# Copies of transposed MLP rows on ScalarE for two sequences, and new orders of the steps on four engines

**Trace summary.** One profiled execution on the slowest core, in us unless ns is written; L12 is line 12 of the kernel. 1 busy time (PEld: TensorE's weight loads), 2 busy tenths in 40 slices (PEclk: granted clock), 3 DMA queues, 4 the chain that ended last, 5 costly groups with the idle time before them and its releaser, 6 DMA issues.

```text
span 724.7 us, 8187 instructions
## 1 busy us (share of the span) xinstructions
PE 480.6 (66%) x2770; PEld 263.8 (36%) x2770; DVE 468.2 (65%) x1099; ACT 344.1 (47%) x516; POOL 191.3 (26%) x230
## 2 busy tenths in 40 slices
PE   1222027226855759768968677869578688898996
PEld 1222025112233433233654522436545511145575
DVE  2789799999898884688768768785439401046102
ACT  2985226524430358934404599523015399942210
POOL 1121442323475510316425112342360000003000
PEclk9999999655987788998997799979879679999999
DMA  9990600130012000000012000000100000000001
GB/s 349 416 312 35 238 5 1 46 128 1 0 17 73 15 2 0 2 1 1 0 48 69 2 1 0 1 1 0 36 9 1 2 0 1 1 1 1 0 1 58
DMA packets 23951, 34.01 MB, mean 47 GB/s; under 512 B 8545, under 2 KB 20442, under 8 KB 23650
## 3 DMA queue, kind: packets, MB, share of 16 engines
q1 hardware_dynamic: 23864, 33.43, 13.5%
q10 hardware_dynamic: 42, 0.01, 0.0%
HBM read 31.29 MB, written 2.15 MB: 46 GB/s over the span
## 4 chain that ended last, share of the span: by engine, by line
PE 43%; DVE 23%; ACT 11%; issue 7%; POOL 4%; SPq 1%; DMA 0%; PEldq 0%; DVEq 0%; ACTq 0%; POOLq 0%
PE banks L1614 8%; PE banks L1602 8%; PE banks L1457 6%; ACT b_arena L1799 5%; PE banks L1536 5%; PE banks L963 3%; PE banks L1524 3%; ACT a_arena L1799 2%; PE banks L1446 2%; PE banks L1583 2%; PE banks L1436 2%; PE banks L982 1%; PE banks L852 1%; DVE b_arena L1622 1%; DVE b_arena L1023 1%
## 5 line engine op out<-in xcount | busy, mean ns | idle before, releaser
L1799 ACT ACTIVATE b_arena<-banks 128x1024 f32<-128x1024 f32 x96 | 93.9, 1039 | 3.7 <-PE banks L1524 3.6
L828 ACT ACTIVATE junk<-a_arena 128x256 bf16<-128x256 f32 (+1 forms) x48 | 27.2, 571 | 88.3 <-DVE a_arena L1001 58.7
L1524 PE MATMUL banks<-b_arena 64*128 64x512 f16 x192 | 39.1, 415 | 23.0 <-ACT b_arena L1799 14.7
L1536 PE MATMUL banks<-b_arena 128*32 128x512 f32 x384 | 52.2, 622 | 1.2 <-DVE b_arena L1725 1.2
L852 PE MATMUL banks<-ident_bf,a_arena 128*128 128x128 bf16 x120 | 16.0, 281 | 44.4 <-DVE a_arena L1023 44.4
L1614 PE MATMUL banks<-W,b_arena 128*128 128x256 f32 x192 | 43.8, 380 | 0.1
L1602 PE MATMUL banks<-b_arena,W 128*128 128x512 f32 x96 | 43.0, 594 | 1.2 <-DVE b_arena L1633 1.2
L963 PE MATMUL banks<-a_arena 128*128 128x512 bf16 x96 | 34.1, 485 | 9.2 <-DVE a_arena L1180 5.5
L1457 PE MATMUL banks<-W,b_arena 128*128 128x512 f32 (+1 forms) x96 | 37.8, 551 | 3.4 <-DVE b_arena L1633 3.4
L1799 ACT ACTIVATE a_arena<-banks 128x1024 f32<-128x1024 f32 x32 | 33.3, 1040 | 12.2 <-PE banks L1524 9.6
L1614 PEld LDWEIGHTS banks<-W,b_arena 128*128 128x128 f32 x192 | 36.1, 190 | 7.2 <-issue 2.6
(11 more groups left out here) (363 smaller groups left out, 1259.0 us busy)
## 6 DMA issues: line engine op xcount, KB each, us to landing
big<-in_L_cond_wa SPq DMA_DIRECT2D x6, 1536.0 KB, 20.2
a_arena<-params_scratch SPq DMA_DIRECT2D x3, 768.0 KB, 5.0
W<-in_L_cond_wm SPq DMA_DIRECT2D x1, 2048.0 KB, 16.2
W<-in_L_cond_W SPq DMA_DIRECT2D x2, 1024.0 KB, 7.8
a_arena<-in_L_cond_wa SPq DMA_DIRECT2D x1, 1792.0 KB, 7.2
a_arena<-in_L_cond_wa SPq DMA_DIRECT2D x1, 1536.0 KB, 12.7
a_arena<-in_x SPq DMA_DIRECT2D x3, 512.0 KB, 3.9
b_arena<-in_L_cond_Wc SPq DMA_DIRECT2D x1, 1536.0 KB
```

Of the source, the lines that this page charges most:

```text
L828: return act.activation(junk[:, t * D:t * D + src.shape[-1]], src, ACT.Square, scale=width ** -0.5, accum_out=to)
L1524: last = pe.matmul(pair(job)[:, e, :], Kst[rows, GH // 2 * g + p, k * P:(k + 1) * P], Qst[rows, GH // 2 * g + p, :], start=True, stop=True)
L1536: last = pe.matmul(values_bank[2 * DH * j:2 * DH * (j + 1), :], Va[:, 2 * kp + a, GH * g + j, :], Pr[:, n % 2, 2 * a + j // 2, j % 2, :], ...
L1799: act.activation(Pr[:, n % 2, j, :, :], pair(job), ACT.Exp).then_inc(l1.freed(job), 1)
```

**Timings so far.**

- time, median of 3 runs: 724.95 us (723.68 to 728.82)
- profiled execution, its own time: 726.46 us
- its span, first to last instruction: 724.7 us
- mean granted TensorE clock: 0.888
- TensorE matmul busy: 480.6 us (66%)
- VectorE busy: 468.2 us (65%)
- ScalarE busy: 344.1 us (47%)
- GpSimd busy: 191.3 us (26%)

**Reference program.**

```python
def _bitlinear(x, w, nw):
    xn = x * rsqrt(mean(square(x), -1) + 1e-08) * nw
    xq = act_quant(xn)      # 127 steps of the row's largest magnitude
    wq = weight_quant(w)    # -1, 0 or 1, times mean(abs(w))
    return xq @ wq.T

# layer 0, for each sequence
mx = layernorm(x) * (1 + sc_msa) + s_msa
i = _bitlinear(mx, wi, ni)
f = sigmoid(_bitlinear(mx, wf, nf))
i = silu(i) * (1 - f)
o = hgrn_scan(i, f)                          # along the 512 rows
g = _bitlinear(mx, wg, ng)
o = rmsnorm(o, gn) * silu(g)
x = x + g_msa * _bitlinear(o, wo, no_)
mlp_in = layernorm(x) * (1 + sc_mlp) + s_mlp
gate, y = split(_bitlinear(mlp_in, wm1, nm1), 2)     # 256 -> 2 x 1024
x = x + g_mlp * _bitlinear(silu(gate) * y, wm2, nm2) # 1024 -> 256

# layer 1, for each sequence: modulated attention with 16 heads of 16, then a gelu MLP 256 -> 1024 -> 256
q, k, v = (xm @ W + b for W, b in ((Wq, bq), (Wk, bk), (Wv, bv)))
x = x + g_msa * (attention(q / 16, k, v) @ Wo + bo)
x = x + g_mlp * (gelu(xm2 @ W1 + b1) @ W2 + b2)
```

**Change tried.** For the first pass of each lane through layer 0 (`first(b)`, sequences 0 and 1), the four copies `take_hT` are issued by ScalarE, as an activation with Copy, in place of VectorE; the passes of sequences 2 and 3 keep them on VectorE. On ScalarE a copy stands ahead of the mean square of tile t, and the last two at the end. All four order strings are new. A digit 2 in VectorE's string is a step of the third stream; its first only starts the generator, and the next three round one piece of the late weights each. The strings are cut here to their first lines.

```diff
 ORDER = {
-    "tensor": "0001000100101000000001111010111011100111111100000011111100000000000201111001101121211011021000110100"
...
-    "vector": "0000110111010101010101201010010100100000210101010101011001000111121010111200001001001010010010101010"
...
-    "scalar": "0000111100102000011100100001111211110000201111100002000111100011100101100111011011001001110111111110"
...
-    "pool": "0000101111010001101011000011110000011010101010110011011201010000100011111011210111100010100000000000"
...
+    "tensor": "0001000001010010010110010001111111011111001120000001111211000000001111201101110101100011100110211100"
...
+    "vector": "0202002110111012010101010101001000001010100101010101010110101000111211011102000010001010112101010101"
...
+    "scalar": "0002011211002001002011100111000011110110001111010000011110011001011111000101110001110001010011010101"
...
+    "pool": "0000111011010001110011001010110000011011100011011010011010101102011010001101101111000110000000000001"
...
 }
@@ -1145,7 +1145,7 @@
                 for t in range(T):
                     yield
                     yield from hidden_vector(v, t, b)
-                    if t >= 2:
+                    if t >= 2 and not first(b):
                         yield
                         take_hT(v, t - 2, b)
                     if t >= 1:
@@ -1155,14 +1155,16 @@
                         yield
                         gated(v, seq, t - 2, b)
 
-                yield
-                take_hT(v, T - 2, b)
+                if not first(b):
+                    yield
+                    take_hT(v, T - 2, b)
                 yield
                 yield from quantise_hidden(v, seq, T - 1, b)
                 yield
                 gated(v, seq, T - 2, b)
-                yield
-                take_hT(v, T - 1, b)
+                if not first(b):
+                    yield
+                    take_hT(v, T - 1, b)
                 yield
                 gated(v, seq, T - 1, b)
                 assert seq.count == DVE_L0, seq.count
@@ -1196,10 +1198,15 @@
                 v.tensor_scalar(uh, uh, col[4], ROUND32, ALU.mult, ALU.add).then_inc(roundh_set, 1)
                 seq.did(v.tensor_scalar(col[10], col[2], WM["wm2"], None, ALU.mult))
 
-            def take_hT(v, t, b):
+            def take_hT(engine, t, b):
                 job = f"hT{t}"
-                l0.wait_filled(v, job, b)
-                v.tensor_copy(qT[:, 2 * (t % 2), :, :].rearrange("p c l -> p (c l)"), half_int(job)).then_inc(l0.freed(job), 1)
+                l0.wait_filled(engine, job, b)
+                to = qT[:, 2 * (t % 2), :, :].rearrange("p c l -> p (c l)")
+                if engine is nc.scalar:
+                    last = engine.activation(to, half_int(job), ACT.Copy)
+                else:
+                    last = engine.tensor_copy(to, half_int(job))
+                last.then_inc(l0.freed(job), 1)
 
             def gated(v, seq, t, b):
 
@@ -1280,6 +1287,9 @@
                 act.wait_ge(dqm_set, b + 1)
                 yield from tanh_gates(act, 0, b)
                 for t in range(T):
+                    if t >= 2 and first(b):
+                        yield
+                        take_hT(act, t - 2, b)
                     yield
                     for s in "ab":
                         l0.wait_read(act, f"u{t}{s}", b)
@@ -1292,6 +1302,10 @@
                     if t < T - 1:
                         yield
                         yield from tanh_gates(act, t + 1, b)
+                if first(b):
+                    for t in range(T - 2, T):
+                        yield
+                        take_hT(act, t, b)
 
             def tanh_gates(act, t, b):
                 hid = Z[:, t % 2, :, :].rearrange("p c l -> p (c l)")
```

More of the change, by code:

```diff
@@ L627 @@
-    "scalar": "0000111100102000011100100001111211110000201111100002000111100011100101100111011011001001110111111110"
-              "0010101101011101000101110000111111011111110000000000011100111011000011001010111110000110000111110000"
-              "1110000111101111111111000011110000001000001010111111101000110010101101010101101110101111010101010101"
-              "01010101010101101010000100001111100111000000",
-    "pool": "0000101111010001101011000011110000011010101010110011011201010000100011111011210111100010100000000000"
-            "110000000000000000000000001110001010000000000000000000001100000000000000011100001101100",
+    "tensor": "0001000001010010010110010001111111011111001120000001111211000000001111201101110101100011100110211100"
+              "0100111010010101111111111110010011111000110110100000111001001101101111110011111111111111101111000110"
+              "0111111111111000000000010100101011001110000100110110110010111111111111000011101000110100000010001100"
+              "1111111010111111111111100100110011111111111111111100001000111100000100011101101100100001101101111000"
+              "1010010010010011110000100110110110101011101011000111000100110101110011110101011101111010110011110101"
+              "0101110011010100100101101000000000100001111110110010010110110101000000010",
@@ new lines @@
+    "vector": "0202002110111012010101010101001000001010100101010101010110101000111211011102000010001010112101010101"
+              "0101110110101000010000101010111110101012110110001110110101010100110101001001110101010101010100100012"
+              "1112010101010101010100101010210101010110101111100100010111111110001001100100000000000000000100000010"
+              "0000000010000001011110000001010010100000101000000000000000000000000000000000000000000000000000101111"
+              "0010001011011010111001110100000000000000000000001000000000001000000010001001001010100000010111000100"
+              "1000000000000000000000000000000000000000000001001011001001001000101001001001011110111011011111101111"
+              "000001100000011001",
@@ new lines @@
+    "scalar": "0002011211002001002011100111000011110110001111010000011110011001011111000101110001110001010011010101"
+              "1111110100011100100111110000111111000011111101111100000000000101101101110000000111101111010001100101"
+              "1110100100111000011111011111111111000001000000001101111011000100011100010101011101010101010101010111"
+              "01010111101101101101010110000100000011111111000000001",
+    "pool": "0000111011010001110011001010110000011011100011011010011010101102011010001101101111000110000000000001"
+            "1000000000000000000000000111100001000000000000110000021000000000000000000110000011011001",
```

**Outcome.** New time over old: 0.9894, so faster.

The kernel after takes 717.59 us (median of 4 runs, 716.97 to 722.35), against 726.7 us for the kernel before in the same comparison (723.68 to 728.82): ratio 0.9894, 95% interval 0.9867 to 0.9921. The ratio is the comparison's own estimate and not the quotient of the two medians, which is 0.9875. By the ratio the change gains 7.7 us (5.7 to 9.7), by the medians 9.1. The kernel before took 724.95 us as the median of its first three runs, on which the prediction was built, and 726.7 as the median of four. The profiled execution took 718.03 us, with a span of 716.2 us and a mean granted TensorE clock of 0.895, against 0.888 before. VectorE is busy 464.0 us, 4.2 less, and ScalarE 351.9 us, 7.8 more. So the eight copies went where the diff says.

A forecast was written before the change was run, and what follows sets the result against it. VectorE was taken to set the time where the change acts, TensorE to bound later stages. Terms 5.4 - 1.4 + 2.5 + 1 = 7.5 us gained on 724.95 us gave 717.5 us, range 708 to 727.

The forecast's parts named there:

- the copies: First pass through layer 0: eight copies leave VectorE, shedding 8 x 0.68 = 5.4 us, less 1.4 us paid again.
- drawing the rounding of the late weights forward: VectorE's roundings, 3 x 1.28 us, move among the layer's first steps; about 2.5 us leave the path.
- the rest of the reordering: Remaining new order: 1 us gained, as a guess, since later stages are bound by TensorE.
- The 1.4 us to be paid again: Each copy on ScalarE is 0.35 us longer; 2.8 us at most is paid again, half counted.
- VectorE has room: From 84.29 to 90.78 us the chain runs over GpSimd and issue, so VectorE can take the second rounding piece soon after.
- later stages are bound by TensorE: At 600 to 700 us TensorE is busy 43.73 and 45.90 of 50 us; VectorE's order gives nothing there.
- The strongest way to slower: Copies hold back ScalarE's tanh, 4 us; second layer's order fits worse, 6 us; half the gain: 731 us; slower, chance 0.09.

**Why the prediction came out at the right time, by the wrong sum.**

The forecast was 717.5 us and the kernel takes 717.59. That the two agree to 0.1 us is luck. The forecast was a gain of 7.5 us on 724.95, and the kernel before then came out at 726.7 in the comparison; the gain measured is 7.7 us by the ratio and 9.1 by the medians. The sum behind the forecast was 5.4 - 1.4 us for the copies, 2.5 us for drawing the rounding of the late weights forward, and 1 us for the rest of the reordering. Only the first part is borne out, and the misses of the others made up for one another.

**The copies: right in size.** Moving eight copies from VectorE, which sets the time in the first 230 us, to ScalarE was forecast to gain 4.0 us. With that move alone, and every other step in its old order, the kernel took 722.42 us against 726.38, ratio 0.9945, a gain of 4.0 us (2.4 to 5.5 by the interval). The parts of the term were off. VectorE's busy time fell by 4.15 us in place of 5.4. The 1.4 us to be paid again for the longer copy (1.02 us against 0.68) was not paid with the old order: TensorE's product behind the copies waited 0.3 us for them, against 2.0 us with VectorE. With the new order of the whole change it waited 2.9 us. The stretch itself became 6.2 us shorter in the trace, of which 4.3 were left at the end of the same execution.

**The rounding: wrong.** The step "there, from 84.29 to 90.78, the chain runs over GpSimd and issue, so VectorE has room. About 2.5 us leave the path" failed. Drawing the rounding forward, with nothing else changed, gave 727.84 us against 726.38, ratio 1.0017 (0.9999 to 1.0035). The first piece does not land in that gap but at 80.5 us, between the statistics of the first layer norm and the step that uses them. It puts its 1.17 us on the chain, and GpSimd's first long step starts 0.9 us later (85.22 us in place of 84.29). The second piece does land in the gap, and the GpSimd step beside it takes 3.32 us in place of 2.35, on the chain. So "VectorE has room" was true of VectorE's time and not of the path: the two pieces cost 1.9 us there, against the 2.4 us of rounding that leaves the chain later. The third stood on the chain again at 96.3 us in that run, 2.23 us long; in the whole change it took 1.28 us and was off the chain.

**The rest of the reordering: far too small, and for the wrong reason.** It was put at 1 us, as a guess, on the ground that "later stages are bound by TensorE", "where an order of VectorE gives nothing". All four engines were reordered, TensorE too. With the copies moved and the new order only in the last stretch (from about 517 us on, layer 1 of sequences 2 and 3), the ratio was 0.9886; with the new order from about 228 us on, it was 0.9842; with the copies alone, 0.9945. So by the ratios the new order is worth about 4.3 us in the last stretch and 3.2 us in the middle one. The traces agree: the middle stretch takes 286.5 to 289.5 us in the five with the old order there and 283.8 to 286.3 in the three with the new one. In the last stretch it removed no idle time in sum: TensorE sat 40.0 us either way, and its 882 matmuls took 161.4 us in place of 167.2 at a granted clock of 0.93 in place of 0.89. "Bound by TensorE" was no reason for a stage to stay as it was, since TensorE's own speed hung on the order. The order moved a wait: at one place TensorE sat 1.69 us with the old order, and two groups of matmuls behind it ran at 1.2 GHz, 1.89 us each; with the new order it sat 0.23 us there, and they ran at 2.4 GHz, 1.07 us each.

**What was missing: the new order of the first 230 us loses, by some 3 us.** With the copies moved, that order in the first stretch alone gave 0.9989 where the old order gave 0.9945. The whole change gave 0.9894 where the old first stretch with the new rest gave 0.9842. By the ratios both pairs put the loss at 3 to 4 us, but their intervals overlap, and by the medians the two losses are 5.2 and 1.2 us. So the times alone do not settle it, the less as three of the seven runs with the new order in the first stretch alone were as fast as the copies alone. The traces are of one mind: with the copies on ScalarE the first stretch takes 150.0 and 152.6 us in the new order and 147.6, 148.3 and 149.0 in the old; with them on VectorE, 156.7 in the new and 153.8 in the kernel before. VectorE sits idle there for 13.3, 15.8 and 13.7 us in the three traces of the new order, and for 12.4, 10.3, 11.7 and 10.8 in four of the old. Some of it shows in single waits: TensorE waited 2.9 and 3.2 us for the eight copies in the new order against at most 0.3 in the old, and VectorE sat 1.2 to 1.9 us near 155 us for a product that stood behind four matmuls of the modulation (the old order waits 1.2 us for such matmuls too, but later). The rounding alone cost 1.2 us by its ratio (0.0017 of 726.4), within its interval of none; no run took the rest apart.

The main cause of the measured 0.9894 is therefore double: the copies off VectorE, 4.0 us, and the new orders behind 228 us, about 7.5 us. The new order ahead of 228 us takes 3 to 4 us back. Together that is 7.5 to 8.5 us, and 7.7 were measured; but the terms come in part from the same runs, so this sum is no check. The new orders without the copies are one: the parts give 3.5 to 4.5 us, and it gained 2.8 (1.2 to 4.3) by its ratio and 4.2 by the medians. The strongest way to slower was that the copies hold up ScalarE and that the second layer's order fits worse. ScalarE did sit 12.4 us waiting for transposes ahead of the copies, and TensorE waited 2.9 us for them in place of 2.0, but moving them gained all the same; and the second layer's order is what gained most.

What stays open is why the middle stretch gains (its clock is 0.89 or 0.90 in every trace shown), and how much each wait in the first stretch costs at the end. In the last stretch it is the order, and not the chance of an execution, that keeps the clock up, for the four traces of each order agree.

**What to carry to other kernels.**

Cut two traces at the same pieces of work, not at the same times, and compare span, busy and idle time of each piece. Take each part of a change by itself, an order of instructions by stretches too: here one stretch lost a part of what the others had gained, and the change without it (0.9842) beats the change (0.9894) by the ratios, though their intervals still overlap a little. Before a step is said to move into an idle gap, look up which instruction stands right ahead of it and which right behind it in the engine's own order, and what runs beside it on the chain: a GpSimd step grew from 2.35 to 3.32 us here.

**What the runs showed of the hardware.**

The same order of instructions can come out several us apart, and the granted clock goes with it. The kernel with the new order in the first stretch alone took 721.51, 722.53 and 723.13 us at mean clocks of 0.894 to 0.897, and 727.62 to 729.61 us at 0.885 to 0.888, in seven runs. The middle stretch in the old order took 286.5, 287.0, 287.3, 288.5 and 289.5 us in five traces. A difference of 2 us between two single traces is thus no finding in this kernel, and the median of a few runs can move by more than one part of the change is worth.

TensorE's idle time in the last stretch was alike in sum, but it lay elsewhere, and the granted clock went with that. With 1.69 or 1.73 us of waiting in front of the first of three groups of transposes, 1.39 in front of the second and 1.32 in front of the third, the last two took 1.89 us each in all four traces; with 0.23, 1.39 and 1.32 us they took 1.07 us each in all four. The granted clock over the second group was 0.50 (1.2 GHz) in the first four and 1.00 (2.4 GHz) in the other four.

What runs beside a GpSimd step goes with its length. GpSimd's TENSOR_TENSOR of 128x1024 f32 near 84 us took 3.32 or 3.33 us in the four traces in which VectorE rounded a weight piece of 128x2048 f32 beside it, and 2.34 or 2.35 in the four in which it did not. The rounding itself took 1.28 us beside that step, and 2.23 beside another GpSimd step, at 96.27 us of one trace.
